# Loads, QR, matrix exponentials and modulations in one block; adapter in groups of four

## The diff under test

The loads, the modulations and the raw skew matrices move into the block of the QR, as pieces of its steps 4, 5, 7, 8 and 11. Each of the three weight products with silu(cond) has its output spread over four groups of 32 partitions. The modulations in the turned layout come from transposes and no longer from a second product with turned weights, and those weights are not loaded. The load of x comes after the round trip of the raw matrices. The exponential is made from its even and odd parts, with a right side of two 64-column matrices in one matmul: 22 units in place of 42, placed in steps 14 to 65. The transposes of x are at the tail of the QR, nine groups of four, with ScalarE copying them. The adapter then takes four sequences at a time in eight groups without loops, and the gate loads and the inverse square roots run in its block. Some weight loads that ScalarE issued at the start are issued at step 18.

```diff
-                        sp.dma_start(x_all[:, :, :], t["x"].rearrange("b t d -> t b d")).then_inc(consts_in, 16)
-
-                        sp.wait_ge(raw_ev_act, 4)
-                        sp.wait_ge(raw_ev_dve, 4)
-                        sp.dma_start(araw_dram.rearrange("b i j -> b (i j)"), araw[:, :]).then_inc(raw_out, 16)
-                        sp.wait_ge(raw_out, 16)
...
-                        pe.wait_ge(skew_in, 32)
-                        for n in range(8):
-                            if n >= 4:
-                                pe.wait_ge(raw_ev_dve if n % 2 else raw_ev_act, (n - 4) // 2 + 1)
-                            nc.tensor.matmul(bank[4 + n % 4][0:B, :], sc0[:, :], sk0[:, n * 512:(n + 1) * 512], start=True, stop=False)
-                            nc.tensor.matmul(bank[4 + n % 4][0:B, :], sc1[:, :], sk1[:, n * 512:(n + 1) * 512], start=False, stop=True).then_inc(raw_mm, 1)
...
-                for i in range(1, R + LAG):
-                    for _ in range(4 if i <= 28 else 7):
+                for i in range(FIRST, R + LAG):
+                    for _ in range(4 if i % 2 else 3):
                         if todo:
...
+                        sp.dma_start(ident[:, :], t["ident"]).then_inc(pt_in, 16)
+                        sp.dma_start(qt[0:R, :], t["pt"]).then_inc(pt_in, 16)
+                        sp.dma_start(cond[:, :], t["cond"]).then_inc(cond_in, 16)
+                        sp.dma_start(sign[:, :], t["sign"]).then_inc(sign_in, 16)
+                        sp.dma_start(sk0, t["skew"][0:P]).then_inc(skew_in, 16)
+                        sp.dma_start(sk1, t["skew"][P:]).then_inc(skew_in, 16)
+                        sp.dma_start(ada0, t["ada"][:, 0:P].rearrange("l k n -> k l n")).then_inc(ada_in, 16)
+                        sp.dma_start(ada1, t["ada"][:, P:].rearrange("l k n -> k l n")).then_inc(ada_in, 16)
+                        sp.wait_ge(raw_ev, 2)
+                        for x in range(2):
+                            for n in range(4):
+                                cols = slice((4 * x + n) * 512, (4 * x + n + 1) * 512)
+                                sp.dma_start(araw_dram.rearrange("b i j -> b (i j)")[:, cols], araw[n * B:(n + 1) * B, x, :]).then_inc(raw_out, 16)
+                        sp.wait_ge(raw_out, 8 * 16)
+                        halves = araw_dram.rearrange("(q h) i j -> h i q j", h=2)
+                        for half in range(2):
+                            sp.dma_start(ex[half * R:(half + 1) * R, :, :], halves[half]).then_inc(raw_back, 16)
+                        sp.wait_ge(ada_mm, 2)
+                        sp.dma_start(x_all[:, :, :], t["x"].rearrange("b t d -> t b d")).then_inc(x_in, 16)
...
+                        sp.wait_ge(ada_mm, 2)
+                        sp.dma_start(x_all[:, :, :], t["x"].rearrange("b t d -> t b d")).then_inc(x_in, 16)
+                        sp.wait_ge(raw_mm, 2)
                         for l in range(L):
                             sp.dma_start(w_raw[l][:, 0, :], t[f"split{l}"]).then_inc(w_in[l], 16)
...
+                        def unit(u):
+
+                            k, h = u // 2 - 4, u % 2
+                            flat64 = pair_of[h][:, 0:512].rearrange("p (q j) -> p q j", j=R)
+                            both = pair_of[h][:, :].rearrange("p (q s j) -> p q s j", s=2, j=R)
+                            act.wait_ge(unit_mm, u + 1)
+                            if u // 2 == 0:
+                                nc.scalar.mul(half_of(ey, h), flat64, -1.0)
+                                nc.scalar.mul(half_of(sc_b, h)[:, :, 0, :], flat64, -1 / 720)
...
+                            elif k < DOUBLINGS - 1:
+                                to = half_of(sc_of[(k + 1) % 2], h)
+                                nc.scalar.mul(to[:, :, 0, :], both[:, :, 1, :], -0.5 if k == 0 else -1.0)
+                                last = nc.scalar.mul(to[:, :, 1, :], both[:, :, 0, :], -2.0 * 4 ** k)
+                            else:
+                                nc.scalar.mul(half_of(tmp, h), both[:, :, 1, :], 2.0 ** DOUBLINGS)
+                                last = nc.scalar.mul(half_of(ey, h), both[:, :, 0, :], -2.0 * 4 ** k)
+                            last.then_inc(unit_ev, 1)
...
+                            if i in (6, 7):
+                                act.wait_ge(raw_mm, i - 5)
+                                nc.scalar.copy(araw[:, i - 6, :], pair45[:, (i - 6) * 512:(i - 5) * 512]).then_inc(raw_ev, 1)
...
+                            if i == 18:
+                                act.wait_ge(tail_set, L)
+                                for l in range(L):
+                                    act.dma_start(w_main[l][:, :], t[f"main{l}"]).then_inc(w_in[l], 16)
+                                    act.dma_start(w_tail[l][0:DT + 1, :], t[f"tail{l}"]).then_inc(w_in[l], 16)
+                                    act.dma_start(w_last[l][:, :], t[f"last{l}"]).then_inc(w_in[l], 16)
...
+                                if step < 2 or step == 3:
+                                    lhs = (ex, ey, None, ex)[step][rows, pair, :]
+                                    rhs = (ex, ey, None, tmp)[step][rows, pair, :]
+                                    dst = pair_of[h][rows, q * R:(q + 1) * R]
+                                else:
+                                    lhs = x2[rows, pair, :] if step == 2 else sc_of[k % 2][rows, pair, 0, :]
+                                    rhs = (sc_b if step == 2 else sc_of[k % 2])[rows, pair, :, :].rearrange("p s j -> p (s j)")
+                                    dst = pair_of[h][rows, q * 2 * R:(q + 1) * 2 * R]
...
+                        def early(i):
+
+                            if i in (4, 5):
+                                if i == 4:
+                                    pe.wait_ge(sc_done, 2)
+                                    pe.wait_ge(skew_in, 32)
+                                for n in range(4):
+                                    cols = slice((4 * (i - 4) + n) * 512, (4 * (i - 4) + n + 1) * 512)
+                                    dst = pair45[n * B:(n + 1) * B, (i - 4) * 512:(i - 3) * 512]
+                                    nc.tensor.matmul(dst, sc0[:, :], sk0[:, cols], start=True, stop=False)
+                                    mm = nc.tensor.matmul(dst, sc1[:, :], sk1[:, cols], start=False, stop=True)
+                                mm.then_inc(raw_mm, 1)
+                            if i in (7, 8):
+                                if i == 7:
+                                    pe.wait_ge(ada_in, 32)
+                                for n in range((4, 2)[i - 7]):
+                                    l, half = (4 * (i - 7) + n) // 2, n % 2
+                                    dst = bank[i - 1][n * B:(n + 1) * B, 0:3 * D]
+                                    cols = slice(half * 3 * D, (half + 1) * 3 * D)
+                                    nc.tensor.matmul(dst, sc0[:, :], ada0[:, l, cols], start=True, stop=False)
+                                    mm = nc.tensor.matmul(dst, sc1[:, :], ada1[:, l, cols], start=False, stop=True)
+                                mm.then_inc(ada_mm, 1)
...
+                        def turned(g):
+
+                            if g == 0:
+                                pe.wait_ge(x_in, 16)
+                                pe.wait_ge(unit_ev, UNITS)
+                            if g >= 4:
+                                pe.wait_ge(xt_ev, g - 3)
+                            if g == 8:
+                                pe.wait_ge(xtail_done, 1)
+                            for s in range(4):
+                                src = x_all[:, 4 * g + s, 0:P] if g < 8 else x_tail[:, 8 * s:8 * s + 8, :].rearrange("p b f -> p (b f)")
+                                mm = nc.tensor.transpose(bank[4 + g % 4][:, s * T:(s + 1) * T], src, ident[:, :])
+                            mm.then_inc(xt_mm, 1)
...
+                            if i == FIRST - 1:
+                                dve.wait_ge(raw_back, 32)
+                                nc.vector.scalar_tensor_tensor(out=ex[:, :, :], in0=ex[:, :, :], scalar=2.0 ** -DOUBLINGS,
+                                                               in1=sign[:, :].unsqueeze(1).to_broadcast([P, PAIRS, R]), op0=ALU.mult, op1=ALU.mult).then_inc(ex_done, 1)
...
+                    @block.sync
+                    def _(sp):
+                        load_gates(sp, 0)
+                        load_gates(sp, 1)
+
+                    @block.tensor
+                    def _(pe):
+                        def front(g):
+                            u = g % 2
+                            if g >= 2:
+                                pe.wait_ge(z_done, g - 1)
+                            for h in range(2):
+                                nc.tensor.matmul(bank[u][h * R:(h + 1) * R, 0:2 * T], u0[:, :], xt_main[:, 4 * g + h:4 * g + 4:2, :], start=True, stop=False)
+                            for q in range(2):
```

(174 more changed lines are left out.)

436 lines of the change are left out of this document (137 added, 299 removed).

## The program it belongs to

```python
# x: (32, 128, 144), cond: (32, 144); P: (144, 64); 16 pairs of sequences
A = skew(silu(cond) @ W.T + b)            # (32, 64, 64), skew symmetric
R = expm(A)
U, _ = qr(P)                              # (144, 64)
z = einsum('btn,nd->btd', x, U)
x = x + einsum('btd,nd->btn', einsum('btd,bde->bte', z, R) - z, U)
# then three transformer layers; each has ada = silu(cond) @ ada_w + ada_b,
# split in shift, scale and gate, and layer 1 starts with a layernorm of x
```

## Where the time went without the edit

| | before |
|---|---|
| median of 3 runs | 1838.65 us (1832.78 to 1844.48) |
| profiled execution | 1841.91 us, span 1840.1 us |
| TensorE busy | 1461.4 us (79%) |
| VectorE busy | 1147.8 us (62%) |
| ScalarE busy | 745.8 us (41%) |
| GpSimd busy | 636.8 us (35%) |
| HBM | 31.25 MB read, 5.35 MB written |

### One profiled run, no edit

One profiled execution on the slowest core, in us unless ns is written; L12 is line 12 of the kernel. 1 busy time (PEld: TensorE's weight loads), 2 busy tenths in 40 slices (PEclk: granted clock), 3 DMA queues, 4 the chain that ended last, 5 costly groups with the idle time before them and its releaser, 6 DMA issues. The chain is left out here.

```text
span 1840.1 us, 40102 instructions
## 1 busy us (share of the span) xinstructions
PE 1461.4 (79%) x14061; PEld 1167.3 (63%) x14061; DVE 1147.8 (62%) x3439; ACT 745.8 (41%) x1710; POOL 636.8 (35%) x978
## 2 busy tenths in 40 slices
PE   0679867378878858748888859949999789999998
PEld 0507754266766747636666647727777578888887
DVE  0007775399999847668888866568888643333321
ACT  0004441011111113248887833338898633333332
POOL 0003461155655612256777722224445310000000
PEclk9999987579999869959999979969999979999999
DMA  4112000211111120010000010010000000000000
GB/s 159 54 25 98 2 2 0 103 12 17 17 16 17 16 60 1 1 53 2 0 0 0 2 53 1 1 52 2 0 0 1 2 1 7 7 7 6 7 7 14
DMA packets 87248, 38.04 MB, mean 21 GB/s; under 512 B 69918, under 2 KB 84526, under 8 KB 85811
## 3 DMA queue, kind: packets, MB, share of 16 engines
q1 hardware_dynamic: 86257, 31.73, 6.8%
q10 hardware_dynamic: 882, 4.87, 0.8%
HBM read 31.25 MB, written 5.35 MB: 20 GB/s over the span
## 5 line engine op out<-in xcount | busy, mean ns | idle before, releaser
L1506 ACT ACTIVATE m_hid<-bank 128x512 f32<-128x512 f32 (+1 forms) x240 | 140.8, 596 | 284.9 <-PE bank L1421 284.7
L1431 PE MATMUL bank<-w_main,m_hid 128*128 128x144 f32 x1536 | 232.0, 296 | 9.0 <-DVE m_upd L1576 6.3
L1431 PEld LDWEIGHTS bank<-w_main,m_hid 128*128 128x128 f32 x1536 | 211.6, 198 | 14.2 <-ACT m_hid L1506 4.7
L858 POOL TENSOR_TENSOR h_pv_prod<-h_prob,h_v 128x2304 f32<-128x2304 f32 x32 | 145.9, 4560 | 134.2 <-ACT h_prob L838 133.7
L1280 DVE TENSOR_REDUCE a_rmax<-bank 128x8 f32<-128x1024 f32 x128 | 156.2, 1220 | 28.7 <-PE bank L1054 26.3
L1525 POOL TENSOR_TENSOR m_lo<-m_h,m_hi 128x512 fp32r<-128x512 f32 x24 | 31.1, 1294 | 403.1 <-ACT m_hi L1488 403.1
L809 PE MATMUL bank<-h_pv_prod,ident 128*128 128x144 f32 x1024 | 153.6, 316 | 3.0 <-POOL h_pv_prod L858 3.0
L809 PEld LDWEIGHTS bank<-h_pv_prod,ident 128*128 128x128 f32 x1024 | 150.5, 218 | 4.4 <-POOL h_pv_prod L858 3.5
L1576 DVE SCALAR_TENSOR_TENSOR m_upd<-bank,m_wts,m_upd 128x144 f32<-128x144 f32 x96 | 30.8, 363 | 175.1 <-PE bank L1431 175.1
L1160 ACT ACTIVATE a_pt<-bank 128x512 f32<-128x512 f32 x256 | 135.9, 579 | 7.0 <-PE bank L1065 7.0
L1418 PE MATMUL bank<-m_hi,w_hi 128*128 128x512 f32 (+1 forms) x240 | 99.7, 415 | 0.0
(11 more groups left out here) (351 smaller groups left out, 3681.2 us busy)
## 6 DMA issues: line engine op xcount, KB each, us to landing
gate_all<-gates_dram SPq DMA_DIRECT2D x6, 2304.0 KB, 8.4
x_all<-in_x SPq DMA_DIRECT2D x1, 2304.0 KB, 18.6
turned<-h_out SPq DMA_DIRECT2D x32, 72.0 KB, 5.5
h_y<-turned SPq DMA_DIRECT2D x32, 72.0 KB, 1.8
out<-x_all SPq DMA_DIRECT2D x8, 288.0 KB, 2.4
sk<-in_skew ACTq DMA_DIRECT2D x1, 2048.0 KB
w_raw<-in_split SPq DMA_DIRECT2D x1, 1368.0 KB
w_raw<-in_stack SPq DMA_DIRECT2D x1, 1368.0 KB
```

The source lines that it names most:

```text
L858: nc.gpsimd.tensor_tensor(pv_prod[:, u, :, :, :], prob[:, u, :, :].rearrange("p h k -> p k h").unsqueeze(3).to_broadcast([P, H, H, DH]), v ...
L1431: mm = nc.tensor.matmul(b_fc2[s // 2][:, (s % 2) * D:(s % 2 + 1) * D], hid[0:k, e % 2 if experts > 1 else u, m, s * T:(s + 1) * T], wt, st ...
L1506: nc.scalar.activation(hid[0:width(m), e % 2 if experts > 1 else u, m, :], bank_of(u, e, m)[0:width(m), :], gelu).then_inc(S["gelu_done"], 1)
```

## Measured

New time over old: 0.9364, so faster.

The changed kernel takes 1721.36 us (median of 4 runs, 1720.8 to 1725.25) against 1840.58 us, a ratio of 0.9364 with a 95% interval of 0.9341 to 0.9386: 119 us or 6.4% faster. The profiled execution took 1725.25 us, with a span of 1723.5 us.

The account below looks back on a forecast made before the run. The serial head was taken to bound the gain, with the layers unchanged: QR to about 192 us, adapter 38 and 3 more end it near 233 us, 123 earlier, giving 1716 us. Predicted 1714 us, range 1686 to 1740.

Parts of the forecast that it names:

- only the head counts, and the layers are untouched: Whole kernel: nothing of the layers starts before 356.2 us; their some 1484 us stay the same instructions.
- What the merged block saves: First block: 140.6 us of loads, products and DRAM round trip stood ahead of the QR, which should now start near 12 us.
- the first 60.7 us before are a wait for the load of x: Head of the kernel before: 60.7 of the 140.6 us ahead of the QR wait for the load of x.
- the QR starts near 12 us: First block: the QR needs only the identity, P and the silu chain, so it starts near 12 us.
- the products put into the QR's steps cost 35 us: QR steps 4 to 11: 512-column products 29 us, 432-column 19, transposes 4; 35 us counted, given column groups and idle TensorE.
- the hope that they run side by side: Products in QR steps 4 to 11: side by side in four column groups they could cost much less.
- the loop itself keeps 1.9 us a step: QR loop: about 1.9 us a step, 125 us; the exponential's units only fill TensorE's idle time.
- the weight loads issued at step 18: QR loop: weight loads issued by ScalarE at step 18 hold up the pivots, 6 us.
- its slow case: QR steps wait on double-length exponential matmuls (125 us), layers' clock falls a tenth (60 us or more): about 1900 us; slower chance 0.01.
- A tail of 14 us: End of the QR block: the tail, with the transposes of x, takes 14 us, ending the QR at about 192 us.
- 38 us for the adapter: Adapter: without transposes, staging copies and loops, about 4.7 us a group of four against 8, 38 us in all.
- the last barrier: Behind the adapter: gate loads hide in it, leaving one small root and a barrier, 3 us.

## Looking back

### Why the prediction was right, and where its terms were off

The main cause of the 119 us is that the head, a serial stretch ahead of the layers, shrank from 356.2 to 237.3 us, while the rest stayed within 2.3 us. Its parts were separated on the chip. The merged block alone, with the adapter and the gate block of before, started the layers at 289.3 us: 66.9 us. The gates and roots put back into a block of their own started the layers 17.4 us later, of which 16.3 us were that block, and what is left, some 35 us, is the adapter in groups of four. Which of its changes (four sequences at a time, no loops, the transposes of x moved out) gives how much wasn't tried.

- *That only the head counts, and the layers are untouched.* Right: 1486.2 us of layers against 1483.9.
- *What the merged block saves.* The direction was right, and the way it works is less overlap than less waiting and less work. With all the condition's products ahead of the QR, nothing overlapped, the kernel was only 16.7 us slower than the changed one (1738.01 against 1721.36 us), and its QR started at 73.7 us, against 140.6 in the kernel before. The 67 us between the two are, by the traces, 41.1 us of loads (the first product runs at 20.8 us and not at 61.9), some 11 us of products (the turned modulations are no longer multiplied out) and some 15 us of DRAM round trip and barrier behind the last product, which now pass beside other products. Not all of it reached the end: from the QR's last step to the adapter's first matmul it was 8.3 us before, 22.3 us in the changed kernel and 22.6 us in the one with the products first, so the merged block gives some 14 us back. That leaves 53 us without any overlap, and the overlap adds 13.9.
- *That the first 60.7 us before are a wait for the load of x.* Only in part. In the kernel before, with x and nine weight loads taken out of the first wait, the first product ran at 41.7 us and not at 61.9, the QR started 17.2 us earlier, and the time fell from 1837.28 to 1820.44 us. The product then waited for the turned modulation weights, and the changed kernel, which does not load them, started its first product at 21.2 us.
- *That the QR starts near 12 us.* It started at 5.5 us: the condition's first activation ran at 3.8 us and not at 10.3, with its load now third in its queue and the large skew loads issued behind it, where they had been issued first on ScalarE's queue. Which of the two did it wasn't tried. With it so early, the QR waited only for the load of P (3.4 us) and the first products made from it.
- *That the products put into the QR's steps cost 35 us.* This term was mis-sized: VectorE waited 53.9 us in the five steps that hold them or follow them. 6.4 us of that is the skew weights still loading, which the sum had left out. The rest, 47.5 us, is the products and transposes at nearly their full length. From one product of 512 columns to the next it was the same 1.84 us with the outputs in four groups of 32 partitions as in the kernel before with all in one, so the hope that they run side by side failed. The Trainium skill, "TensorEngine Tiling (Array Packing)", in Key Properties, says that different tiles can load weights and multiply in parallel. Here the weight load of the next group started at 24.89 us, together with its matmul and 1.84 us after the one at 23.05 us, just as inside a group, so this trace shows no such overlap. The forecast's 1.85 us is this pace; the length of one such matmul is 1.92 us, and it overlaps the next.
- *That the loop itself keeps 1.9 us a step, since the exponential only fills TensorE's waits.* Right: 180.8 us from first to last step, less the 53.9 and about 2.5 us for the weight loads issued at step 18 (predicted: 6), is 124 us against the 125 forecast. Leaving out four of seven doublings did not shorten the loop (it ended 1.9 us later) and left the time at 1721.03 us. What the forecast named as its slow case, steps twice as long and a lower clock in the layers, did not come: late steps take 1.8 us in both kernels, and the mean granted clock over the layers is 0.91 in both.
- *A tail of 14 us.* From the last step at 186.3 us to the adapter's first matmul at 208.65 it was 22.3 us, 8 us more than forecast. GpSimd set the end: its last weight subtraction began at 201.07 us and took 5.97 us. In the kernel before it had ended at 261.9 us, inside the loop; now the subtractions follow the additions of the new exponential, which last to the loop's end. ScalarE's late tanh held the store of the gates until 203.3 us. With the last two subtractions and the tanh left out the adapter started at 203.3 us and the kernel took 1713.81 us. The transposes of x, which the forecast had counted into the tail, cost nothing while GpSimd ends later: the merged block without them ended no earlier (adapter's first matmul at 209.1 us). With the two side jobs gone they come last, at 201.9 us.
- *38 us for the adapter.* It took 26.9 us, 208.65 to 235.6. VectorE sets its pace with 2.55 us a group, two additions of two sequences each and the statistics of four in a row without a wait, where the forecast had 4.7 us a group.

The start, the weight loads at step 18 and the adapter had been counted 6.5, 3.5 and 11 us too dear, the loop and the last barrier 2 us together, and the products with their load and the tail 19 and 8 us too cheap. So the head was forecast at 233 us and measured at 237.3, and the time at 1714 against 1721.36 us: close, partly because errors of both signs cancel, which is luck. The forecast's own sum gives 1716 us; for the last 2 us it names no reason.

### What to carry to other kernels

When stages before a serial chain are merged into it, add up what is put into the chain at its full length, and look for the wait on its loads; the gain comes from what no longer has to be loaded, waited for or computed, and the overlap may be the small part (13.9 of 66.9 us here). Work that only fills an engine's idle time can be cut by a third without making the chain shorter; ask instead what stands behind it in each engine's program. After such a merge read what every engine does last before the barrier: here the subtractions of GpSimd, which had ended inside the loop before, and one tanh held a block open for 5.4 us.

### What the runs showed of the hardware that was not expected

VectorE's operations with both inputs in SBUF took several times their length when GpSimd was subtracting at the same time. The timeline of VectorE and GpSimd in the changed kernel:

```profile
187.86 1.40 POOL L313 TENSOR_TENSOR w_lo<-gate_all,w_hi 128x576 fp32r<-128x576 f32 x1
...
188.08 1.25 DVE L619 TENSOR_TENSOR sgn<-sgn,rn_diag 64x64 f32<-64x64 f32 x1
...
192.85 2.32 POOL L314 TENSOR_TENSOR w_st<-gate_all,w_st 128x1008 fp32r<-128x1008 f32 x1
...
193.50 1.75 DVE L632 SCALAR_TENSOR_TENSOR ct<-cw,ident 64x64 f32<-64x64 f32 x1
```

and of VectorE in the kernel before, where GpSimd was idle there:

```profile
267.63 0.22 DVE L583 TENSOR_TENSOR sgn<-sgn,rn_diag 64x64 f32<-64x64 f32 x1
...
270.54 0.22 DVE L594 SCALAR_TENSOR_TENSOR ct<-cw,ident 64x64 f32<-64x64 f32 x1
```

The same two operations took 1.25 and 1.75 us in place of 0.22, and each ended within 0.1 us of GpSimd's (188.08 + 1.25 = 189.33 and 187.86 + 1.40 = 189.26; 195.25 and 195.17). The Trainium skill, "SBUF — State Buffer", in Who interferes with whom, states that a VectorE instruction with two inputs in SBUF contends with a GpSimd instruction that reads SBUF, and that the port pair they share is an exclusive lock. The trace agrees: VectorE's operation, begun second, ended only with GpSimd's. The control is the kernel with three doublings, where GpSimd's subtractions end at 179.2 us; its timeline of VectorE:

```profile
188.98 0.22 DVE L619 TENSOR_TENSOR sgn<-sgn,rn_diag 64x64 f32<-64x64 f32 x1
...
193.36 0.22 DVE L632 SCALAR_TENSOR_TENSOR ct<-cw,ident 64x64 f32<-64x64 f32 x1
```

The two make VectorE's chain 2.6 us longer. That they cost the kernel time isn't shown, since GpSimd itself ends the block later.

The other surprise is that removing work from TensorE did not shorten a chain that passes through it. With four doublings left out, the exponential was over before the loop was, and from 157 to 183 us TensorE had 84 matmul instructions in place of 292. The granted clock there was 0.50, the level of 1.2 GHz, against 1.00, that of 2.4 GHz, in the changed kernel, and a step took about 1.89 us in place of 1.79. GpSimd's subtractions are not the cause: from 162 to 167 us it did nothing in this run, and a step still took 1.89 us. Earlier, from 138 to 154 us, with the exponential still running, the clock was 1.00 in this run as in the changed kernel, and a step took 1.8 us in both.
